# Eleven dense tiles instead of nine in the attention layers of a sparse graph network

## The diff under test

`HEAD` goes from 8 to 10, so the dense tiles are 0 to 9 and 31, eleven in all, and 21 tiles are sparse. `step_us`, by which the plan spaces the starts of sparse tiles, goes from 3.1 to 2.5. The two tiles that change sides have 10 slots each, so each of the layers 1 to 3 issues 152 row gathers instead of 172 and works on 88 dense chunks instead of 72. By the plan's arithmetic the last finish stands at step 102 instead of 90, and the last score at step 87 instead of 71; sparse tiles start 4 to 6 steps apart through most of the plan instead of 3 to 5. Layer 1 gathers two more mask tiles, and layers 2 and 3 load two more each.

```diff
-HEAD = 8
+HEAD = 10
...
     Q = N // 1024
-    plan = Plan(T, 3.1)
+    plan = Plan(T, 2.5)
     assert T == 2 * LONGER
```

## The computation

```python
h = relu(layernorm(x)); x = x + max over neighbours of h                       # layer 0
h = relu(layernorm(x)); x = x + relu(relu(softmax(mask(q @ k.T)) @ v @ W1 + b1) @ W2 + b2)   # layer 1
h = relu(layernorm(x)); x = x + softmax(leaky(h*w0 @ h.T + b) where adj == 1) @ h            # layer 2
h = relu(layernorm(x)); x = x + elu(softmax(leaky(f1[i] + f2[j]) where adj > 0) @ (h @ W))   # layer 3
```

## Where the time went without the edit

| what | value |
|---|---|
| median of 3 runs | 1365.26 us |
| the profiled execution's own time | 1364.14 us |
| its span | 1362.2 us |
| busy: DVE / POOL / ACT / PE | 948.8 / 948.1 / 677.2 / 673.8 us |
| first row gather (L662) of layers 1, 2, 3 | 538.35, 828.27, 1099.06 us |
| 850 to 900 us: PE / DVE / ACT / POOL busy | 41.39 / 41.24 / 32.29 / 37.81 us |
| 1170 to 1220 us: PE / DVE / ACT / POOL busy | 46.13 / 33.30 / 34.69 / 37.81 us |

### One profiled run, no edit

How to read it: one execution, slowest core, us unless ns; L and a number is a source line. 1 busy time by engine, 2 the same in 40 slices (tenths; PEclk the granted TensorE clock), 3 DMA queues, 4 the chain that set the end, 5 groups by cost and what they waited for, 6 DMA issues and landing times.

```text
span 1362.2 us, 14129 instructions
## 1 busy us (share of the span) xinstructions
PE 673.8 (49%) x3705; PEld 482.7 (35%) x3739; DVE 948.8 (70%) x2666; ACT 677.2 (50%) x1371; POOL 948.1 (70%) x1002
## 2 busy tenths in 40 slices
PE   0000000000000134868878865889888469989963
PEld 0000000000000022446656653566566436667653
DVE  6698869887750532767788883888787836666754
ACT  3744333432030245445766744666767446666741
POOL 1667777777776764777777656777777567777776
PEclk9999999999999999889999976899999879999995
DMA  8887877873137432645544414323323143324221
GB/s 290 305 280 272 279 251 240 278 256 111 44 125 238 111 107 50 225 159 175 178 143 138 139 39 122 97 84 115 84 83 113 42 138 84 115 84 115 53 53 45
DMA packets 98362, 199.57 MB, mean 147 GB/s; under 512 B 18212, under 2 KB 43816, under 8 KB 93672
## 3 DMA queue, kind: packets, MB, share of 16 engines
q1 hardware_dynamic: 65368, 113.26, 24.2%
q0 software_dynamic: 32912, 85.36, 21.9%
HBM read 172.85 MB, written 25.71 MB: 146 GB/s over the span
## 4 chain that ended last, share of the span: by engine, by line
POOL 30%; DVE 24%; issue 18%; PE 10%; DMA 9%; ACT 9%; POOLq 0%; DVEq 0%; another core or an unknown queue 0%; ACTq 0%; SPq 0%
POOL adj_groups L662 14%; POOL work L601 8%; DMA work<-table,early_slots 4%; DVE work L1685 4%; DVE rows L1385 3%; DVE work L1677 3%; PE ps_acc L898 3%; POOL work L641 3%; POOL sorted_rows L611 2%; DVE score_s L1661 2%; ACT work L1141 2%; DVE work L1651 2%; DVE work L1626 2%; PE ps_big L871 2%; POOL out_dram L630 2%
## 5 line engine op out<-in xcount | busy, mean ns | idle before, releaser
L662 POOL DMA_INDIRECT adj_groups<-table,rows x516 | 489.4, 949 | 172.7 <-issue 152.1
L601 POOL DMA_INDIRECT work<-table,early_slots x256 | 246.1, 961 | 120.8 <-issue 111.4
L898 PE MATMUL ps_acc<-hs_rows,pT 128*128 128x128 f32 x1728 | 242.4, 285 | 39.9 <-ACT pT L1149 25.1
L898 PEld LDWEIGHTS ps_acc<-hs_rows,pT 128*128 128x128 f32 x1728 | 218.0, 198 | 52.9 <-ACT pT L1149 41.0
L1039 ACT ACTIVATE hT<-adj_groups,minus_half 128x4096 bf16<-128x4096 int32 x32 | 118.7, 3708 | 160.3 <-DMA adj_groups<-in_adj_dram 160.2
L1626 DVE CUSTOM_DVE_ANT_0 work<-ps_big,adj_groups 128x512 f32<-128x512 f32 x216 | 147.9, 685 | 71.4 <-ACT adj_groups L1134 49.1
L1346 DVE FIND_INDEX8 found_at<-ones,adj_groups 128x8 uint32<-128x520 int32 x256 | 177.0, 692 | 0.0
L719 PE MATMUL ps_big<-onehot_b,before_b 128*128 128x400 bf16 x2 | 0.8, 516 | 293.0 <-DVE onehot_b L1414 293.0
L1149 ACT ACTIVATE pT<-ps_big 128x512 f32<-128x512 f32 x216 | 127.7, 591 | 30.0 <-PE ps_big L886 29.7
L886 PEld LDWEIGHTS ps_big<-ident,work 128*128 128x128 f32 x864 | 111.1, 145 | 84.2 <-issue 71.5
L886 PE MATMUL ps_big<-ident,work 128*128 128x128 f32 x864 | 134.3, 280 | 1.8 <-issue 0.2
(11 more groups left out here) (221 smaller groups left out, 1307.0 us busy)
## 6 DMA issues: line engine op xcount, KB each, us to landing
adj_groups<-in_adj_dram SPq DMA_DIRECT2D x32, 2048.0 KB, 9.4
adj_groups<-mask SPq DMA_DIRECT2D x18, 1024.0 KB, 5.3
mask<-adj_groups SPq DMA_DIRECT2D x9, 1024.0 KB, 4.4
adj_groups<-table,rows POOLq DMA_INDIRECT x516
hs_rows<-table SPq DMA_DIRECT2D x12, 512.0 KB, 5.7
work<-table,early_slots POOLq DMA_INDIRECT x256
rows<-sorted_rows SPq DMA_DIRECT2D x1, 2304.0 KB, 16.0
table<-hs_rows SPq DMA_DIRECT2D x4, 512.0 KB, 6.4
```

The costliest lines, as they stand in the source:

```text
L601: pool.indirect_dma_start(early_rows[:, b, k, :], None, tables[0], bass.IndirectOffsetOnAxis(ap=early_slots[:, b, k:k + 1], axis=0))\
L662: pool.indirect_dma_start(gathered[k % 3][:, s * width:(s + 1) * width], None, tables[layer], bass.IndirectOffsetOnAxis(ap=rows[:, t, s:s ...
L898: mm = pe.matmul(ps_acc[:, 0:D], pT[:, g % 2, b * P:(b + 1) * P], hs[:, j, :], start=(j == 0), stop=(j == T - 1))
```

## On the chip

The edit cost 1.7% of the run time.

The changed kernel takes 1388.41 us (median of 4 runs, 1386.27 to 1389.08) against 1365.4 us for the kernel before (also the median of 4); the ratio is 1.0168, 95% interval 1.0152 to 1.0184. It is 23 us slower.

A forecast was written before the change was run, and what follows sets the result against it. GpSimd's gather queue and TensorE's dense chunks, side by side, bound the three attention layers; 3 x (45 - 15) - 12 = +78 us, less 20 us for fewer VectorE interruptions: 1365 + 58 = 1423 us, 8 times in 10 between 1385 and 1452.

The forecast's parts named there:

- the last score would be two tile periods (45 us) later in each layer: TensorE, each attention layer: two added dense tiles, 16 chunks, put the last score matmul 2 x 22.3 = 45 us later.
- 22.3 us for a tile: TensorE, layer 3 before the change: eight dense chunks, one dense tile, take 1195.09 - 1172.80 = 22.3 us.
- gathers hardly set the pace of the dense chunks: TensorE, layer 3: hardly any of a dense tile's 22.3 us is a wait for gathers.
- Layer 1's stall of 14 us between two scores: Layer 1, 596.60 to 610.88 us: mask gather queued behind five tiles of row gathers, then four shorter; about 12 us back.
- 20 us for sparse work further apart: All layers: sparse tiles come further apart, VectorE interrupts the scores a little less; 20 us taken off.
- the mask behind four shorter tiles of gathers instead of five: GpSimd queue, layer 1: mask gather waits behind four shorter tiles of row gathers, giving about 12 us back.
- the drains would shrink by 15 us each: After each layer's last score, some 61, 57 and 64 us before: 12 to 20 us less, 15 in the middle.
- the freed gathers are worth something: After each layer's last score: fewer gathers wait at the end; part of the estimated 12 to 20 us less.
- 15 steps of the interleaved plan instead of 19: Plan from last dense score to last finished row: 15 steps where it had 19; supports 12 to 20 us less.
- The way to the other side: Sparse work and gather queue held the chunk pace; drains 25 us shorter, stall gone, about 1350 us; faster by over 0.2%: 0.08.
- the chunk pace at 2.41 us: Dense chunks, in the way to the other side: pace falls to 2.41 us, the quickest step of the trace.
- The direction: Whole kernel: slower by over 0.2%, chance 0.90; within 0.2% 0.02; faster by over 0.2% 0.08.

## Afterwards

### Why the change cost 23 us, and where the prediction went wrong

**The main cause.** The change adds two dense tiles to each of the layers 1 to 3. A tile is eight chunks of 512 nodes, each a step of a chain through TensorE and ScalarE. Call the time from the first to the last score matmul of a layer its score phase, and the rest, up to the next layer, its drain. The 16 added chunks took 44.6, 45.1 and 43.2 us, 133 us in all. Of these 111 us came back, 70 because the drains got shorter and 41 because the first 72 chunks did, and 22 us are what is left.

TensorE's own work sets most steps of the added chunks: without the bf16 matmul that adds the mask in layers 2 and 3 the changed kernel took 1368.84 us instead of 1388.41, so of 39 us less work on TensorE 20 us show. In the added chunks alone 2.1 and 2.6 us of 3.4 show; the steps in which ScalarE makes exponents stay as long as they were. The saved gathers are worth little because nobody waited for most of them: taking only the 60 gathers out of the kernel before gave 1350 us, some 15 us for 75 us of GpSimd's queue, and putting 60 back into the changed kernel cost 6 us.

**What pays most of it back is the longer dense chain itself,** because sparse tiles now run beside its added chunks and not behind them. With eleven dense tiles and the spacing of before (`step_us` 3.1) no sparse tile starts after the last score where six did: the drains sum to 96 us instead of 182, the score phases to 752 us instead of 620, and the kernel took 1413 us against 1365. The new spacing (2.5) starts the sparse tiles further apart. It takes 41 us out of the score phases and leaves three sparse tiles in the drains, which grow by 16 us: 1388 us. With nine dense tiles it takes 40 us out of the score phases too, but leaves ten sparse tiles and adds 83 us of drains: 1406 us. So at the old spacing the two dense tiles cost 48 us, and at the new one they gain 17. In layer 1 the drain takes 31.9, 41.1, 61.2 and 90.6 us with none, three, six and ten sparse tiles left.

Point by point:

- *That the last score would be two tile periods (45 us) later in each layer:* right for the added chunks, 44.6, 45.1 and 43.2 us. The prediction took 22.3 us for a tile; the changed kernel's layer 3 has 21.7.
- *That gathers hardly set the pace of the dense chunks:* right in layers 2 and 3, where 20 fewer gathers in the kernel before moved the score phases by 0.5 and 1.8 us, and in part wrong in layer 1 (next point).
- *Layer 1's stall of 14 us between two scores, of which 12 would come back, and 20 us for sparse work further apart:* together 32 us; the first 72 chunks got 26.8, 9.2 and 5.2 us shorter, 41 us in all. The split was off: in layer 1 the gather of the fourth dense tile's mask was not the only late one. Moved ahead alone, it left the time unchanged (ratio 0.9994), because the next mask's gather went out at 624.7 us as before and ScalarE waited 12.8 us for that one. In the changed kernel it goes out at 610.5 us. The prediction had the mask behind four shorter tiles of gathers instead of five. It is the four that count, and they come from the spacing; the shorter tiles alone do nothing: eleven dense tiles with the old spacing still stand 14.5 us there, nine with the new spacing don't.
- *That the drains would shrink by 15 us each:* this is the step that failed, in size and in its reason. They shrank by 20.1, 20.2 and 29.8 us, 70 us where 45 were forecast: 25 of the 35 us between the predicted 1423 and the measured 1388. I had reasoned from "the freed gathers are worth something" and from 15 steps of the interleaved plan instead of 19 behind the last score. Fewer gathers alone took 0.5 and 1.1 us off the drains of layers 1 and 2 and 11.4 off layer 3's, where VectorE had waited 21.7 us for gathers to land. What a drain in layers 1 and 2 holds is the sparse tiles still to do, and the plan left three of them instead of six; left none, with the old spacing, the drains shrank by 86 us in all. Most of it is VectorE's work (46.9 us busy of 61.2 in layer 1 before, 29.2 of 41.1 after). That it is this work which sets the length is argued from these shares; no run took work from VectorE there alone, and TensorE's lower clock in the long drains is not told apart from it. The number of steps was counted, the work in them wasn't.
- *The way to the other side, the drain 25 us shorter and the chunk pace at 2.41 us, about 1350 us:* its first half nearly happened (23 us a layer). The stall went too. The pace didn't fall to 2.41 us: the steps with ScalarE's exponents stay at 3.1 us and more, two of eight in layer 3 and three in layer 2.

The direction was right, the size more than twice too large (+58 for +23), since it is the small difference of large terms; 1388 lies 3 us inside the lower end of the stated range of 1385 to 1452. What stays open is how the shorter first 72 chunks divide between spacing as such and smaller sparse tiles; the four combinations of dense tiles and spacing tell only that spacing is the larger part in layers 1 and 2. In layer 3 it isn't so: with eleven dense tiles the first 72 chunks took 193.5 us at 3.1 and 187.9 at 2.5, with nine 193.1 and 192.4.

### What to carry to other kernels

When work moves from one engine to another in a staged pipeline, price it by phase: what it adds where the receiving engine sets the pace, and what it frees where the giving one does. Here 75 us of queue time bought some 15 us. In an interleaved plan, count the work left behind the longest chain, not the steps: the four combinations of chain length and spacing, 1365 us (nine dense tiles, 3.1), 1388 (eleven, 2.5), 1406 (nine, 2.5) and 1413 (eleven, 3.1), show that neither setting is good or bad by itself. And a stall ended at one transfer of a full queue appears at the next, so look at where the queue stands there before counting the gain.

### What the runs showed of the hardware

TensorE's granted clock is lower in phases where it has gaps. In the kernel before (windows of the drains of layers 1 and 3; the columns are the window, its length, busy time and instructions of PE, PEld, DVE, ACT and POOL, the granted clock, the DMA share and GB/s):

```profile
767.10:828.30 61.20, 36.86 (x211) 30.31 (x209) 46.85 (x134) 31.09 (x96) 33.27 (x36) 0.72 0.24 74
1298.40:1362.20 63.80, 31.10 (x186) 27.20 (x186) 31.40 (x91) 19.21 (x52) 43.62 (x46) 0.72 0.19 48
```

and in the changed kernel:

```profile
785.60:826.70 41.10, 27.26 (x196) 23.06 (x194) 29.16 (x90) 24.76 (x72) 13.54 (x15) 0.88 0.25 83
1350.50:1384.50 34.00, 22.48 (x178) 20.11 (x176) 19.90 (x63) 16.52 (x40) 14.54 (x15) 0.88 0.13 32
```

The granted clock is 0.72 in the longer drains and 0.88 in the shorter ones, against 0.95 to 0.99 from a layer's first gather to its last score in both kernels; a value between one half and one is a mixture of the levels 1.2 and 2.4 GHz. No run here held the clock fixed, so what part of a drain it costs isn't shown. The stall in layer 1 of the kernel before shows the price of one pair of matmuls: over it the granted clock is 0.70 (596.60 to 610.90 us); ahead of it the two matmuls of a chunk's scores took 1.02 us (at 596.60), right behind it 1.92 us (at 610.88).
